# Query moves of the attention stacks issued on ScalarE's DMA queue instead of SyncE's

### What is the reference?

```python
h = _layernorm(x) * (1 + ca) + sa                    # ca, sa: rows made from c and wmod
q, k, v = (heads(h @ w + b) for w, b in ((wq, bq), (wk, bk), (wv, bv)))   # 16 heads of 8
scores = einsum('bhnqd,bhnkd->bhnqk', q_blocks, k_blocks) / sqrt(8)
probs = softmax(where(abs(col - row - 128) <= 128, scores, -inf))
x = x + ga * ((probs @ v_blocks) @ wo + bo)
h = _layernorm(x) * (1 + cb) + sb
x = x + gb * moe(h)                                  # top 2 of 8 experts, 128 -> 512 -> 128
```

### What does the change do?

The six query moves of each batch leave SyncE's program and are issued by ScalarE: those of batch 0 behind one another in the first step, and those of the later batches in the step before their first scores, those of part 0 in place 0, of part 1 in place 1 and of part 2 in place 2, each ahead of the exponentials of that place. For batches 1 and 2 that is a step later than SyncE had them. The waits and the transfers are the same.

```diff
--- before.py
+++ after.py
@@ -283,8 +283,6 @@
                 if part == 0 and b >= RING:
                     sp.wait_ge(s["scoresB"], 16 * (b - RING + 1))
                 for slot in range(NSLOT):
-                    if QP[slot] == part:
-                        sp.dma_start(qs[16 * slot:16 * slot + 16, r], parts[:, b % 2, 0, part, :]).then_inc(stack_in[r], 16)
                     if KP[slot] == part:
                         for h in range(H2):
                             lo = 16 * slot + D * h
@@ -391,6 +389,20 @@
             def cast_part1(b):
                 act.wait_ge(s["resid_ready"], b + 1)
                 nc.scalar.copy(parts[:, b % 2, :, 1, :], resid[:]).then_inc(s["part1_cast"], 1)
+
+            def move_q(b, part):
+
+                r = b % RING
+                act.wait_ge(s[("part_cast", "part1_cast", "part2_ready")[part]], b + 1)
+                if part == 0 and b == 0:
+                    act.wait_ge(s["stack_const0"], 1)
+                elif part == 0 and b < RING:
+                    act.wait_ge(s["stack_const1"], b)
+                if part == 0 and b >= RING:
+                    act.wait_ge(s["scoresB"], 16 * (b - RING + 1))
+                for slot in range(NSLOT):
+                    if QP[slot] == part:
+                        act.dma_start(qs[16 * slot:16 * slot + 16, r], parts[:, b % 2, 0, part, :]).then_inc(stack_in[r], 16)
 
             def m_copy(b, half):
 
@@ -457,6 +469,11 @@
                         cast_part(step + AHEAD)
                     if j == (4 if step == -AHEAD else 6) and has(step + AHEAD):
                         cast_part1(step + AHEAD)
+                    if j == 4 and step == -AHEAD:
+                        for part in range(3):
+                            move_q(0, part)
+                    if j in (0, 1, 2) and 1 <= step + AHEAD - 1 < B:
+                        move_q(step + AHEAD - 1, j)
                     if j == 5 and has(step):
                         m_copy(step, 0)
                     if j == 7 and has(step - 2):
```

### What did one profiled run look like?

The page is one execution under the profiler, slowest core; times in us unless marked ns, Lnnn a source line. Parts: engine busy times, 40 slices in busy tenths (PEclk is TensorE's granted clock), DMA queues, the critical chain, the costliest instruction groups (busy, mean ns, idle before and its releaser), DMA issues. The chain is left out here.

```text
span 351.0 us, 6883 instructions
## 1 busy us (share of the span) xinstructions
PE 279.3 (80%) x2281; PEld 205.7 (59%) x2281; DVE 227.4 (65%) x573; ACT 185.1 (53%) x406; POOL 181.0 (52%) x269
## 2 busy tenths in 40 slices
PE   3538799999998999999854254999999999999300
PEld 2214354555554555655424134999999999999200
DVE  4638889688888799887236894555555455554074
ACT  7422376767676767576620014455556655555150
POOL 4300136355656465656651025377777777775221
PEclk9999899999999999999895555899999999999855
DMA  3622231464637372300000001011111111112282
GB/s 92 156 64 66 67 118 44 114 192 109 210 69 246 68 241 67 111 1 18 1 17 15 16 0 35 20 53 47 48 47 53 47 46 54 47 46 39 65 228 90
DMA packets 36243, 26.89 MB, mean 77 GB/s; under 512 B 4088, under 2 KB 31752, under 8 KB 36208
## 3 DMA queue, kind: packets, MB, share of 16 engines
q1 hardware_dynamic: 33232, 20.88, 21.6%
q0 software_dynamic: 2496, 5.12, 5.7%
q10 hardware_dynamic: 480, 0.47, 0.4%
HBM read 15.41 MB, written 4.67 MB: 57 GB/s over the span
## 5 line engine op out<-in xcount | busy, mean ns | idle before, releaser
L807 DVE TENSOR_REDUCE negm<-psA 128x4 f32<-128x1024 f32 x64 | 78.1, 1222 | 17.6 <-PE psA L1129 16.6
L419 ACT ACTIVATE probs<-psB 128x512 f32<-128x512 f32 x128 | 71.2, 594 | 23.7 <-PE psB L1151 23.2
L577 POOL TENSOR_SCALAR_AFFINE_SELECT probs<-probs 128x512 f32<-128x512 f32 x64 | 39.1, 636 | 44.6 <-ACT probs L419 44.5
L688 POOL DMA_INDIRECT y_d<-kd,sca_idx x39 | 45.3, 1161 | 22.9 <-ACT kd L485 22.9
L1285 PE MATMUL psA<-kd,probs 128*128 128x128 f32 x416 | 53.1, 284 | 0.0
L1126 PE MATMUL psA<-kd,qs 96*128 96x512 bf16 x128 | 48.0, 398 | 6.2 <-DMA qs<-parts 4.7
L1285 PEld LDWEIGHTS psA<-kd,probs 128*128 128x128 f32 x416 | 51.1, 201 | 0.0
L683 POOL DMA_INDIRECT kd<-h_d,gat_idx x39 | 38.2, 980 | 18.5 <-PE psO L1277 9.7
L1151 PE MATMUL psB<-qs,kd 98*128 98x256 bf16 x256 | 46.2, 279 | 1.5 <-ACT probs L419 1.2
L1295 PE MATMUL psM<-probs,kd 128*128 128x128 f32 x312 | 41.3, 275 | 0.4 <-ACT kd L485 0.4
L1295 PEld LDWEIGHTS psM<-probs,kd 128*128 128x128 f32 x312 | 37.9, 192 | 0.6 <-DVE kd L1018 0.6
(11 more groups left out here) (185 smaller groups left out, 403.1 us busy)
## 6 DMA issues: line engine op xcount, KB each, us to landing
w_sb<-in_L_ffn_experts_w_dram SPq DMA_DIRECT2D x12, 512.0 KB, 5.0
qs<-parts SPq DMA_DIRECT2D x48, 64.0 KB
kd<-parts SPq DMA_DIRECT2D x96, 32.0 KB
mod_sb<-mod_d SPq DMA_DIRECT2D x8, 320.0 KB, 5.1
probs<-y_d SPq DMA_DIRECT2D x8, 256.0 KB, 4.9
h_d<-h SPq DMA_DIRECT2D x8, 128.0 KB, 1.9
out_dram<-probs SPq DMA_DIRECT2D x4, 256.0 KB, 2.3
x_sb<-in_L_attn_x_dram SPq DMA_DIRECT2D x1, 640.0 KB, 9.4
```

What stands on the lines that cost most here:

```text
L419: nc.scalar.activation(probs[:, kt, n % PRING], psB[:, kt, :].rearrange("p (h q) -> p h q", h=H2), ACT.Exp).then_inc(s["exped"], 1)
L577: nc.gpsimd.affine_select(out=u, in_=u, compare_op=ALU.is_ge, fill=0.0, base=0, pattern=[[0, 2 * H2], [-sign, P]], channel_multiplier=sign ...
L688: pool.indirect_dma_start(y_d, bass.IndirectOffsetOnAxis(ap=sca_idx[:, n:n + 1], axis=0), ys[:, r], None).then_inc(scattered[r], 16)
L807: nc.vector.tensor_reduce(negm[:, b % 2, :, :, j], psA[:, n % 2].rearrange("p q (h k) -> p q h k", h=H2), AX.X, ALU.max, negate=True).then ...
```

### How fast was the old version?

| | |
|---|---|
| time, median of 3 runs | 351.47 us |
| profiled execution | 352.73 us, its span 351.0 us |
| TensorE busy | 279.3 us (80%) |
| VectorE busy | 227.4 us (65%) |
| ScalarE busy | 185.1 us (53%) |
| GpSimd busy | 181.0 us (52%) |

### What was expected?

The prediction took TensorE to bound the attention, with ScalarE close behind. It summed 351.5 - 2 (start) + 7 (steps) to 356 as printed, and forecast 355.5 us, range 348.5 to 361 us, with chance 0.65 of slower.

### Did it help?

Change in run time: +2.5%.

The changed kernel takes 360.94 us (median of 10 runs) where the kernel before takes 351.25 us beside it. The ratio is 1.0251, 95% interval 1.0204 to 1.0298; it leaves out runs of 698.41 and 363.53 us as slow ones, and the others lie in two groups, 358.07 to 359.46 us and 362.37 to 363.28 us, of which the profiled run is the longest. The kernel became about 9 us slower. I had forecast slower, but only by about 4 us.

A forecast was written before the change was run, and what follows sets the result against it.

The forecast's parts named there:

- The bound: In the attention TensorE bounds, busy 16.67 of 17 us, and can't make up a later score buffer.
- The gain at the start: At the start, first scores wait for moves until 25.64 us; without six query moves on SyncE, 2 us gained.
- the cost of a step: In attention steps, six issues (3.6 us) against about half of ScalarE's free 3.9 us: 1.2 us a step, 7 us lost.
- The way to the other side: In the attention, issues overlap running activations and score buffers absorb the rest; only the start counts, 349 us; faster 0.25.

### Why the prediction had the direction right and the size wrong

**The main cause.** The kernel became slower (360.94 us against 351.25) because three transfers are issued back to back on ScalarE's instruction queue ahead of the first exponentials of a step, the turn of one batch. In the trace of the changed kernel they take 1.9 to 2.8 us in each of the five steps from the first with exponentials on, ScalarE computes nothing for 1.5 to 2.4 us of it, and TensorE, whose two score buffers are then full, waits. With only those three issues of a later batch on ScalarE the kernel took 359.77 us (351.8 before). With all six, but spread one to a place (a step has eight places, one for each pair of heads), it took 350.15 us beside the same 351.8. Tiny transfers at the same places, with the real moves left on SyncE, gave 360.81 us against 351.25. So it is mainly the burst of issues, not their number in a step, the bytes or the queue. With the real moves of the later batches, instead of the tiny ones, the kernel took 363.41 us; what makes up that rest stays open.

**The bound was named rightly.** The prediction said that TensorE bounds the attention and could not catch up a late score buffer. TensorE's idle time ahead of those scores rose from 1.5 to 8.7 us, and the last exponential of the attention moved from 176.86 to 188.44 us.

**The gain at the start came out, in part by another way.** I counted 2 us. With batch 0's moves alone on ScalarE the kernel takes 348.89 us against 351.25, 2.4 us less. In the changed kernel the first scores start 3.88 us earlier; batch 2's rows, which come 0.88 us later and for which TensorE then waits 1.66 us, limit the gain as I had said. But in the trace with batch 0's moves alone the first step with exponentials begins only 1.30 us earlier (39.29 against 40.59). That step is then 1.07 us shorter (15.38 against 16.45) at a granted clock of 1.00 against 0.90, which I had not counted. The Trainium skill, page "DMA: Bandwidth & Descriptors", section "Issuing engines are not separate DMA queues", says that issuing from several engines only saves the sequencer's issue time and calls it "usually small relative to the DMA itself". The trace agrees on what is saved: key and query moves are issued side by side from 11.63 and 11.88 us. Here that time is not small: an issue of 512 bytes took a median of 0.611 us of ScalarE's queue, where its transfer had landed 2.3 us (median) after the issue.

**The step that failed is the cost of a step.** The prediction held the 3.6 us of six issues against about half of ScalarE's free 3.9 us, which lie in places 0 to 2, and took 1.2 us a step, 7 us in all. Its own numbers give more: 3.6 less half of 3.9 is 1.65 us a step, 9.9 us in six steps, and for the 0.45 us in between it gives no reason. (The sum as printed, 351.5 - 2 + 7, is also 356.5 and not 356.) Between the changed kernel (360.94 us) and the one with batch 0's moves alone (348.89 us) lie 12 us, 2.0 us a step. The steps are not alike either: against the kernel before, the first four with exponentials lost 2.6, 4.5, 1.4 and 3.7 us, and the last two together 0.6 us. Two things are wrong in that term.

First, the free time of a step was summed, as if an issue in one place could use the slack of another. The slack has to be had in the place itself: one issue of 0.57 us behind the modulation copy delays the exponential by 0.17 us of idle time, three take 1.89 us and leave 1.49. The three issues of places 1 and 2, which I charged at the same rate, cost almost nothing beyond those of place 0 (359.77 us without them, 360.94 with them). Part of the reason shows in the trace: one issue in place 1 ran during an exponential. The waiting itself came out near the forecast, 7.2 us more than before against my 7, but by luck: it is there in full with only the three issues of place 0 (9.1 us of idle time), and nearly gone with all six spread (1.6 us).

Second, I had no term for TensorE's clock, and in the profiled execution that is the size that was missing. TensorE is busy 284.8 us there, and 277.9 us with batch 0's moves alone, for the same 2281 matmuls. That is 6.9 of the 14.4 us between the two spans, as much as the 7.2 us of added waiting. The windows show where: after the held-up stretch at 59 to 62 us, with TensorE busy for 1.18 of 3 us, the granted clock is 0.50 at 62 to 66 us, the lower level of 1.2 GHz, and after the one at 102 to 106 us it averages 0.66 at 106 to 110. These lie in the second and the fourth step, which lost most, 4.5 and 3.7 us. How much it adds varies from trace to trace: with only the three issues of place 0 TensorE was busy 280.7 us, hardly more than the 280.2 us of the kernel with one issue a place, which lost nothing, and there the loss was nearly all waiting.

That the stalls bring the clock down is read from this order and was not tried by itself. The traces bear it out in part. In the second to fourth step the granted clock is 1.00 throughout in the three without bursts (the kernel before, batch 0's moves alone, one issue a place), and 0.85 to 0.93 in at least one of these steps in all five with bursts. In the first step it falls without bursts too, to 0.90 in the kernel before and to 0.81 with one issue a place. The Trainium skill, page "TensorE: Matmul & The Clock Gate", section "Terms", puts the penalty of a stretch at the lower clock at its length times one half; the trace agrees roughly, as a mean clock of 0.85 over the 22.30 us of the second step means 6.7 us at the lower level, a loss of 3.3 us by that rule, and TensorE was busy 2.8 us longer for the same 150 matmuls.

**The way to the other side was half true.** I named overlap of an issue with a running activation as what could end it at 349 us. It exists (an issue at 82.86 us lies within the exponential of 82.75), but it covers about one issue. A burst of three runs past it, whether it stands ahead of place 0's exponentials or behind them (359.2 us). Behind them, TensorE's idle time ahead of the scores fell to 4.5 us, but it then waited 3.7 us for another piece of ScalarE's work, the copy of the row maxima.

### What carries over to other kernels?

When a transfer's issue is moved to a compute engine's queue, read how long that engine can be held at that very point before its consumer stalls, and not how much of the step it is free. Here one issue of 0.6 us a place was nearly free, and with three in a row in the first place, each of the first four steps with exponentials took 1.3 to 3.6 us longer. Moving only the moves of the first batch, while ScalarE has no exponentials yet, kept the gain (348.89 us) without the loss.

### What did the runs show of the hardware that I had not expected?

- The issue of a transfer on ScalarE's queue takes about the same time for 512 bytes (median 0.611 us) as for 64 KB (0.622 us), but it isn't steady in a burst: in one, two issues took 2.66 us. With one issue a place the median was 0.565 us and none took more than 0.713 us. What stretched them was not tried.
- Short stalls can count twice. In the changed kernel's trace TensorE, held up for at most 2.0 us at a time, then had stretches with the granted clock at 0.50, and the added busy time (6.9 us) was as large as the added waiting (7.2 us). With only the three issues of place 0 it was not: TensorE's waiting was as long, and its busy time 280.7 us instead of 284.8.
- Within one execution of one kernel, steps of one kind differ in this: the stalls at 59 to 62 us and 102 to 106 us were followed by the lower clock, the one near 83 us (0.65 us of waiting) was not.
